# A gated graph layer: every matmul of the edge loop on half rows, in pairs on different PSUM banks

## The chip, the cores and the metric

One core of one Trainium2 chip. The metric is device time in microseconds of one execution; a run of the kernel before took 1510.84 us (median of 3, 1510.47 to 1515.82).

## The reference

For 106,250 edges (50,000 random pairs in both directions, and a loop at each node), sorted by destination, and 6,250 nodes with 256 features:

```
ei   = concat(x[src], edge_attr)                 # 256 + 64 features
core = relu(ei @ W1 + b1) @ W2 + b2              # 256 features
gate = sigmoid(ei @ Wg + bg)
agg  = segment_sum(gate * core, dst)
out  = layernorm(agg + x) * gamma + beta
y    = layernorm(x + out)                        # no scale, no offset
```

All arrays are fp32.

## The kernel before, in words

A first stage multiplies each node's row with W1 and Wg once, adds the biases (DVE, L685) and stores a table of 6,250 x 512 in HBM. The last stage does the two layer norms over the nodes. Between them lies the edge loop, which this document is about.

The loop goes over 208 quads of 512 edges (four tiles of 128). POOL gathers a quad's table rows by indirect DMA, four instructions of 128 rows each (L883), into a ring of six buffers. PE multiplies in fp32r, with operands split into a high and a low part, so that a product takes three matmuls (high-high, high-low, low-high). For quad q the order on PE is:

- transposes (L554): eight, gathered rows (left half, for W1) into the hidden bank pair `ps_h`, [feature, edge];
- front: 12 matmuls that add the edge attributes' part to `ps_h` (L569) and 12 for the gate, `ps_g` (L578). Edge attributes have 64 features, so these have 64 rows each and run in pairs, one pair member on array rows 0 to 63, the other on 64 to 127, each into its own bank;
- segment sum of quad q-3 (L603): eight matmuls with a 0/1 selection matrix `sel` add the messages into a window of 128 nodes, `ps_sum`;
- core of quad q-1 (L589): 24 matmuls with W2 into `ps_c`.

ACT and DVE empty and fill the banks. ACT's written order in the cycle of quad q: seed `ps_c` with the bias b2 for core q-1 (L414, once DVE has read message q-2 out of it), hidden high of q (ReLU, L440), every third cycle the window's sum (L429), message high of q-2 (L421), gate of q (sigmoid, L450), seed `ps_g` with the gathered right half of q+1 (L408). DVE's: message q-2 (core times gate, L695), edge high of q+1 (L708), selection of q-2 (L719), edge low of q+1 (L712), hidden low of q (L725), message low of q-2 (L699). Each engine executes its own list in order and waits on counting semaphores. POOL adds a window's sum to the node sums in HBM by indirect DMA (L896) each third quad.

`ps_h`, `ps_g` and `ps_c` have two banks each and one copy only: a bank is written again when it has been read. The matmuls accumulate onto what ACT has seeded.

Of the kernel before, what the change touches and what calls it, by code (L numbers as in the profile page):

```python
# [58 lines left out]
def gnn_program(nc, xT, x, src_t, dst_t, dst, eaT, w1, b1, w2, b2, wg, bg, gamma, beta, ident_d, iota_d, out):  # L59
# [3 lines left out]
    with ExitStack() as ctx:  # L63
# [3 lines left out]
        def sem(name):  # L67
            return ctx.enter_context(nc.semaphore(name))
# [6 lines left out]
        ps_h = ps_hb[:].rearrange("p a (c e) -> p a c e", c=2)  # L75
        ps_g = ps_gb[:].rearrange("p a (t f) -> p (a t) f", t=2)
# [108 lines left out]
        ea_hi_done = sem("ea_hi_done")  # L185
        ea_lo_done = sem("ea_lo_done")
        gathered = [sem(f"gathered{i}") for i in range(RING)]
        h_ready = sem("h_ready")
        g_ready = sem("g_ready")
        hhi_done = sem("hhi_done")  # L190
        hlo_done = sem("hlo_done")
# [57 lines left out]
        def pass_start(eng, ps):  # L249

            eng.wait_ge(pass_open, ps + 1)
# [131 lines left out]
        def _(act):  # L383
# [24 lines left out]
                nc.scalar.activation(ps_g, gat[:, i, :, H:], ACT.Copy).then_inc(g_seeded, 1)  # L408

            def seed_core(q, first=False):  # L410
                if not first:

                    act.wait_ge(msg_done, q)
                nc.scalar.activation(ps_c, b2_b[:], ACT.Copy).then_inc(c_seeded, 1)  # L414

            def msg_high(q, first=False):
                act.wait_ge(msg_done, q + 1)
                if not first:

                    act.wait_ge(seg_done, q)  # L420
                nc.scalar.activation(m_hi[:], msg[:], ACT.Copy).then_inc(mhi_done, 1)  # L421
# [9 lines left out]
            def act_cycle(ps, b, i, n=2 * RING, last=False):  # L431

                q = ps * QUADS + (b * RING + i)
                if n >= 1:
                    seed_core(q - 1, first=n == 1)
                act.wait_ge(h_ready, q + 1)
                if n >= 2:

                    act.wait_ge(core_ready, q - 1)
                nc.scalar.activation(h_hi[:, i % 2], ps_h, ACT.Relu).then_inc(hhi_done, 1)  # L440
                if n >= RING - 1 and i % QPG == QPG - 1:

                    copy_sum(q - QPG, ps * WINS + (b * 2 + i // QPG - 1), (i // QPG + 1) % 2, first=n < RING + QPG)
                if n >= 2:
                    msg_high(q - 2, first=n == 2)
                act.wait_ge(g_ready, q + 1)
                if n >= 2:

                    act.wait_ge(msg_done, q - 1)
                nc.scalar.activation(gate[:, i % 2], ps_g, ACT.Sigmoid).then_inc(gate_done, 1)  # L450
                if not last:

                    act.wait_ge(gate_done, q + 1)
                    seed_gate(ps, b, i + 1)
# [60 lines left out]
        def _(pe):  # L515
# [29 lines left out]
            def transpose_gathered(ps, b, i, q, first=False):  # L545

                if not first:

                    pe.wait_ge(hlo_done, q)
                pe.wait_ge(gathered[i], (ps * USES[i] + b) * 64 + 64)  # L550
                for t in range(TPQ):
                    for c in range(2):

                        nc.tensor.matmul(ps_h[:, t // 2, c, (t % 2) * P:(t % 2 + 1) * P].bitcast(F32R),  # L554
                                         gat[:, i, t, c * P:(c + 1) * P].bitcast(F32R), ident_r[:],
                                         start=(t % 2 == 0 and c == 0), stop=False, is_transpose=True,
                                         skip_group_check=True)
# [3 lines left out]
            def front(q, p):  # L561

                pe.wait_ge(ea_lo_done, q + 1)
                for c in range(2):
                    for n, (ea, w) in enumerate(TERMS):
                        for half in range(2):

                            rows = slice(half * DE, half * DE + DE)
                            mm = nc.tensor.matmul(ps_h[:, half, c, :], w[rows, c * P:(c + 1) * P], ea[rows, p, :],  # L569
                                                  start=False, stop=(c == 1 and n == 2), skip_group_check=True)  # L570
                mm.then_inc(h_ready, 1)

                pe.wait_ge(g_seeded, q + 1)
                for t in range(2):
                    for n, (ea, w) in enumerate(TERMS):
                        for half in range(2):
                            rows = slice(half * DE, half * DE + DE)
                            mm = nc.tensor.matmul(ps_g[:, half * 2 + t, :], ea[rows, p, t * P:(t + 1) * P], w[rows, H:],  # L578
                                                  start=False, stop=(n == 2), skip_group_check=True)
                mm.then_inc(g_ready, 1)  # L580

            def core(q, p):

                pe.wait_ge(c_seeded, q + 1)
                pe.wait_ge(hlo_done, q + 1)
# [22 lines left out]
            def pe_cycle(ps, b, i, n=RING):  # L608

                q = ps * QUADS + (b * RING + i)  # L610
                transpose_gathered(ps, b, i, q, first=n == 0)
                front(q, i % 2)
                if n >= 3:
                    segment(q - 3, (i + 1) % 2, ps * WINS + (b * 2 + (i // QPG - 1)), i % QPG, first=n == 3)
                if n >= 1:
                    core(q - 1, (i + 1) % 2)


            pe.wait_ge(w_lo_done, 3)
            more = passes(pe)  # L620
            with pe.Fori(0, more + 1) as ps:
                pass_start(pe, ps)
                for i in range(RING):
                    pe_cycle(ps, 0, i, n=i)
                with pe.Fori(1, BLOCKS) as b:
                    for i in range(RING):
                        pe_cycle(ps, b, i)
                for i in range(TAIL):
                    pe_cycle(ps, BLOCKS, i)
                q = ps * QUADS + QUADS  # L630
                gc = ps * WINS + (WINS - 1)
                segment(q - 3, (QUADS - 3) % 2, gc - 1, 1)
                core(q - 1, (QUADS - 1) % 2)
                segment(q - 2, (QUADS - 2) % 2, gc - 1, 2)
                segment(q - 1, (QUADS - 1) % 2, gc, 0, last=True)

        @block.vector
        def _(dve):
# [49 lines left out]
            def message(q, p, first=False):  # L688

                dve.wait_ge(core_ready, q + 1)  # L690
                dve.wait_ge(gate_done, q + 1)
                if not first:

                    dve.wait_ge(mlo_done, q)
                nc.vector.tensor_tensor(msg[:], ps_c, gate[:, p], ALU.mult).then_inc(msg_done, 1)  # L695

            def msg_low(q):
                dve.wait_ge(mhi_done, q + 1)
# [22 lines left out]

            def hidden_low(q, p):

                dve.wait_ge(hhi_done, q + 1)
                nc.vector.scalar_tensor_tensor(out=h_lo[:, p], in0=ps_h, scalar=0.0, in1=h_hi[:, p].bitcast(F32),  # L725
                                               op0=ALU.max, op1=ALU.subtract).then_inc(hlo_done, 1)

            def dve_cycle(ps, b, i, n=RING, last=False):

# [233 lines left out]
```

## Time and profile before

| | |
|---|---|
| median of 3 runs | 1510.84 us |
| the profiled execution | 1509.43 us |
| its span (first to last instruction) | 1507.5 us |
| PE busy | 1380.0 us (92%) |
| DVE busy | 1134.7 us (75%) |
| ACT busy | 1132.1 us (75%) |
| POOL busy | 1050.5 us (70%) |
| mean busy share of the 16 DMA engines in the loop | about 0.75 |

Busy times are sums over the span; the loop fills it from about 109 to 1411 us. Matmuls are pipelined, their ends are modelled, and two of a pair run at once, so a rate is read from starts. "Idle before" names what ended an engine's idle time.

### The profile page before, as it was taken

The numbers are of one execution on the slowest core, as the hardware profiler recorded it, in microseconds if no ns is written. First come the engines' busy times: TensorE is split into PE (matmuls) and PEld (weight loads), VectorE is DVE, ScalarE is ACT, GpSimd is POOL, SyncE is SP. The second block draws the span as 40 slices with busy tenths as digits, with TensorE's granted clock in tenths as the row PEclk, the third lists the DMA queues.
The fourth block names the chain that finished last, engine by engine and source line by source line (L and its number), as shares of the span: only waits on it lengthen the run. The fifth ranks groups of instructions, "written<-read, shape, count | busy, mean of one in ns | idle before, by whom it ended". The sixth has DMA issues, their size and how long they took to land.

```text
span 1507.5 us, 37234 instructions
## 1 busy us (share of the span) xinstructions
PE 1380.0 (92%) x13612; PEld 1319.2 (88%) x13612; DVE 1134.7 (75%) x1649; ACT 1132.1 (75%) x1305; POOL 1050.5 (70%) x912
## 2 busy tenths in 40 slices
PE   6959999999999999999999999999999999999500
PEld 4749999999999999999999999999999999999500
DVE  4537777777777777777777777777777777777797
ACT  2118888888888888888888888888888888888478
POOL 1337777777777777777777777777777777777100
PEclk9979999999999999999999999999999999999855
DMA  8977777777777777777777777777777777778443
GB/s 286 339 229 219 196 196 195 195 195 196 196 195 197 196 195 196 195 196 195 195 196 195 196 196 195 195 195 195 196 195 195 196 196 196 195 196 275 152 155 138
DMA packets 125191, 303.44 MB, mean 201 GB/s; under 512 B 18924, under 2 KB 57286, under 8 KB 125045
## 3 DMA queue, kind: packets, MB, share of 16 engines
q0 software_dynamic: 76640, 227.34, 57.5%
q1 hardware_dynamic: 48229, 75.48, 16.3%
q10 hardware_dynamic: 288, 0.26, 0.1%
q8 instruction: 10, 0.16, 0.0%
q14 instruction: 24, 0.20, 0.0%
HBM read 274.48 MB, written 34.93 MB: 205 GB/s over the span
## 4 chain that ended last, share of the span: by engine, by line
PE 89%; DVE 5%; DMA 3%; ACT 1%; POOL 1%; issue 1%; SPq 0%; ACTq 0%; DVEq 0%; POOLq 0%
PE ps_cb L589 39%; PE ps_sb L603 16%; PE ps_hb L569 12%; PE ps_gb L578 10%; PE ps_hb L554 9%; PE ps_hb L541 4%; DVE n_sum L820 1%; DVE n_sum L807 1%; DMA node_table<-n_sum 1%; DVE n_bn L783 1%; POOL gat L883 1%; DMA x_raw<-in_xT 1%; DMA node_sum<-win_sum,sum_idx 1%; DMA gat<-node_table,src_idx 0%; DVE n_x_late L852 0%
## 5 line engine op out<-in xcount | busy, mean ns | idle before, releaser
L883 POOL DMA_INDIRECT gat<-node_table,src_idx x832 | 906.8, 1090 | 273.8 <-issue 231.9
L589 PE MATMUL ps_cb<-w_hi,h_hi 128*128 128x256 f32 x1664 | 469.2, 282 | 1.4 <-ACT ps_cb L414 1.4
L589 PE MATMUL ps_cb<-w_hi,h_lo 128*128 128x256 f32 x1664 | 468.2, 281 | 0.0
L589 PE MATMUL ps_cb<-w_lo,h_hi 128*128 128x256 f32 x1664 | 468.1, 281 | 0.0
L725 DVE SCALAR_TENSOR_TENSOR h_lo<-ps_hb,h_hi 128x1024 fp32r<-128x1024 f32 x208 | 254.7, 1225 | 180.5 <-ACT h_hi L440 180.5
L414 ACT ACTIVATE ps_cb<-b_b 128x1024 f32<-128x1024 f32 x208 | 214.1, 1029 | 197.7 <-DVE msg L695 197.7
L695 DVE TENSOR_TENSOR msg<-ps_cb,gate 128x1024 f32<-128x1024 f32 x208 | 254.7, 1224 | 101.4 <-PE ps_cb L589 101.4
L589 PEld LDWEIGHTS ps_cb<-w_hi,h_hi 128*128 128x128 f32 x1664 | 313.4, 188 | 1.9 <-ACT ps_cb L414 1.8
L589 PEld LDWEIGHTS ps_cb<-w_lo,h_hi 128*128 128x128 f32 x1664 | 313.5, 188 | 0.0
L589 PEld LDWEIGHTS ps_cb<-w_hi,h_lo 128*128 128x128 f32 x1664 | 313.1, 188 | 0.0
L699 DVE TENSOR_TENSOR m_lo<-msg,m_hi 128x1024 fp32r<-128x1024 f32 x208 | 254.9, 1225 | 23.8 <-ACT m_hi L421 23.5
L408 ACT ACTIVATE ps_gb<-gat 128x1024 f32<-128x1024 f32 x208 | 214.3, 1030 | 53.7 <-DMA gat<-node_table,src_idx 32.8
L603 PE MATMUL ps_sb<-m_hi,sel 128*128 128x256 f32 x832 | 227.9, 307 | 2.9 <-DVE m_lo L699 2.9
L421 ACT ACTIVATE m_hi<-msg 128x1024 fp32r<-128x1024 f32 x208 | 220.1, 1058 | 12.7 <-PE ps_sb L603 1.1
L440 ACT ACTIVATE h_hi<-ps_hb 128x1024 fp32r<-128x1024 f32 x208 | 209.9, 1009 | 1.9 <-PE ps_hb L569 1.9
L450 ACT ACTIVATE gate<-ps_gb 128x1024 f32<-128x1024 f32 x208 | 210.5, 1012 | 0.0
L603 PE MATMUL ps_sb<-m_lo,sel 128*128 128x256 f32 x832 | 206.5, 281 | 0.0
L554 PE MATMUL ps_hb<-ident_r,gat 128*128 128x128 f32 x1664 | 167.2, 244 | 18.8 <-DMA gat<-node_table,src_idx 17.5
L603 PEld LDWEIGHTS ps_sb<-m_hi,sel 128*128 128x128 f32 x832 | 156.3, 188 | 30.6 <-issue 3.0
L554 PEld LDWEIGHTS ps_hb<-ident_r,gat 128*128 128x128 f32 x1664 | 158.7, 141 | 19.7 <-DMA gat<-node_table,src_idx 17.4
L603 PEld LDWEIGHTS ps_sb<-m_lo,sel 128*128 128x128 f32 x832 | 157.0, 189 | 0.0
L896 POOL DMA_INDIRECT node_sum<-win_sum,sum_idx x70 | 119.3, 1704 | 42.6 <-issue 20.1
(82 smaller groups left out, 1974.8 us busy)
## 6 DMA issues: line engine op xcount, KB each, us to landing
ea_raw<-in_eaT SPq DMA_DIRECT2D x138, 192.0 KB
gat<-node_table,src_idx POOLq DMA_INDIRECT x832
node_table<-n_sum SPq DMA_DIRECT2D x48, 256.0 KB, 6.6
n_sum<-node_sum SPq DMA_DIRECT2D x16, 384.0 KB, 3.7
out<-n_sum SPq DMA_DIRECT2D x16, 384.0 KB, 2.6
x_raw<-in_xT SPq DMA_DIRECT2D x6, 896.0 KB, 9.9
node_sum<-in_x SPq DMA_DIRECT2D x6, 896.0 KB
n_x<-in_x SPq DMA_DIRECT2D x8, 384.0 KB, 9.6
```

The source lines that it names most:

```text
L408: nc.scalar.activation(ps_g, gat[:, i, :, H:], ACT.Copy).then_inc(g_seeded, 1)
L414: nc.scalar.activation(ps_c, b2_b[:], ACT.Copy).then_inc(c_seeded, 1)
L421: nc.scalar.activation(m_hi[:], msg[:], ACT.Copy).then_inc(mhi_done, 1)
L440: nc.scalar.activation(h_hi[:, i % 2], ps_h, ACT.Relu).then_inc(hhi_done, 1)
L450: nc.scalar.activation(gate[:, i % 2], ps_g, ACT.Sigmoid).then_inc(gate_done, 1)
L554: nc.tensor.matmul(ps_h[:, t // 2, c, (t % 2) * P:(t % 2 + 1) * P].bitcast(F32R), gat[:, i, t, c * P:(c + 1) * P].bitcast(F32R), ident_r[: ...
L589: mm = nc.tensor.matmul(ps_c[:, t, :], a[:, p, t // 2, c, (t % 2) * P:(t % 2 + 1) * P], b[:, c, :], start=False, stop=(t % 2 == 1 and n == ...
L603: mm = nc.tensor.matmul(ps_sum, sel[:, p, t, :], m[:, t, :], start=(j == 0 and t == 0 and m is m_hi), stop=((j == QPG - 1 or last) and t = ...
L695: nc.vector.tensor_tensor(msg[:], ps_c, gate[:, p], ALU.mult).then_inc(msg_done, 1)
L699: nc.vector.tensor_tensor(m_lo[:], msg[:], m_hi[:].bitcast(F32), ALU.subtract).then_inc(mlo_done, 1)
L725: nc.vector.scalar_tensor_tensor(out=h_lo[:, p], in0=ps_h, scalar=0.0, in1=h_hi[:, p].bitcast(F32), op0=ALU.max, op1=ALU.subtract).then_in ...
L883: nc.gpsimd.indirect_dma_start(gat[:, i, t, :], None, node_table, bass.IndirectOffsetOnAxis(ap=src_idx[:, col:col + 1], axis=0)).then_inc( ...
```

## The change

Transposes, segment sum and core are cut into matmuls on 64 array rows as the front already was. In the steady cycle (`row_cycle`, from the fourth quad on, all but the last) PE alternates a matmul on rows 0 to 63 with one on rows 64 to 127, and the two of a pair write different banks: front against segment sum, front against front, the two halves of the core bank, the two halves of the hidden bank. Where the halves change banks, PE waits on its own semaphores (`seg_passed`, `core_passed`, `trans_passed`). The transposes of quad q+1 move from the start of the next cycle into and behind the core of q-1. ACT's seed of the core bank and hidden high, and DVE's message and hidden low, become two instructions each, one per bank. Left out below are the new semaphores and changed counts of waits (`msg_done` and `hlo_done` now count two per quad).

```diff
             def seed_core(q, first=False):
-                if not first:
-                    act.wait_ge(msg_done, q)
-                nc.scalar.activation(ps_c, b2_b[:], ACT.Copy).then_inc(c_seeded, 1)
+                for half in range(2):
+                    if not first:
+                        act.wait_ge(msg_done, q * 2 + (half - 1))
+                    nc.scalar.activation(ps_c[:, half * 2:half * 2 + 2, :], b2_b[:, half * 2:half * 2 + 2, :],
+                                         ACT.Copy).then_inc(c_seeded, 1)
+
+            def hidden_high(q, p):
+                act.wait_ge(h_first, q + 1)
+                nc.scalar.activation(h_hi[:, p, 0], ps_h[:, 0], ACT.Relu).then_inc(hhi_done, 1)
+                act.wait_ge(h_ready, q + 1)
+                nc.scalar.activation(h_hi[:, p, 1], ps_h[:, 1], ACT.Relu).then_inc(hhi_done, 1)
...
+            LO, HI = slice(0, DE), slice(DE, P)
+            def transpose_part(rows, i, t, c):
+                e = t % 2 * P + rows.start
+                return nc.tensor.matmul(ps_h[:, t // 2, c, e:e + DE].bitcast(F32R),
+                                        gat[rows, i, t, c * P:(c + 1) * P].bitcast(F32R), ident_r[rows, rows],
...
+            def segment_part(rows, p, k, j):
+                return nc.tensor.matmul(ps_sum, sel[rows, p, k // 2, :], (m_hi, m_lo)[k % 2][rows, k // 2, :],
...
+            def core_part(rows, p, bank, k):
+                t, c = k // 6, k // 3 % 2
+                a, w = ((h_hi, w2_hi), (h_hi, w2_lo), (h_lo, w2_hi))[k % 3]
+                return nc.tensor.matmul(ps_c[:, bank * 2 + t, :], a[rows, p, bank, c, t * P:(t + 1) * P], w[rows, c, :],
...
+            def row_cycle(ps, b, i, n):
+                q, p, o, j = ps * QUADS + (b * RING + i), i % 2, (i + 1) % 2, i % QPG
+                nb, ni = (b, i + 1) if i + 1 < RING else (b + 1, 0)
+                pe.wait_ge(ea_lo_done, q + 1)
...
+                pe.wait_ge(sel_ready, q - 2)
+                pe.wait_ge(mlo_done, q - 2)
+                for k in range(5):
+                    front_part(LO, p, k)
+                    segment_part(HI, o, k, j)
+                front_part(LO, p, 5).then_inc(h_first, 1)
+                segment_part(HI, o, 5, j)
+                pe.wait_ge(g_seeded, q + 1)
+                front_part(LO, p, 6)
+                segment_part(HI, o, 6, j)
+                front_part(LO, p, 7)
+                segment_part(HI, o, 7, j).then_inc(seg_passed, 1)
+                for k in range(4):
+                    front_part(LO, p, 8 + k)
+                    front_part(HI, p, k)
+                pe.wait_ge(seg_passed, ps * (QUADS - 4) + (b * RING + (i - 2)))
+                segment_part(LO, o, 0, j)
+                front_part(HI, p, 4)
+                segment_part(LO, o, 1, j)
+                front_part(HI, p, 5).then_inc(h_ready, 1)
+                for k in range(5):
+                    segment_part(LO, o, 2 + k, j)
+                    front_part(HI, p, 6 + k)
+                segment_part(LO, o, 7, j).then_inc(seg_done, 1)
+                front_part(HI, p, 11).then_inc(g_ready, 1)
+                pe.wait_ge(c_seeded, q * 2)
+                for k in range(11):
+                    core_part(LO, o, 0, k)
+                    core_part(HI, o, 1, k)
+                pe.wait_ge(hlo_done, q * 2 + 2)
+                pe.wait_ge(gathered[ni], (ps * USES[ni] + nb) * 64 + 64)
+                core_part(LO, o, 0, 11)
+                core_part(HI, o, 1, 11).then_inc(core_passed, 1)
+                for k in range(4):
+                    transpose_part(LO, ni, 2 + k // 2, k % 2)
+                    mm = transpose_part(HI, ni, k // 2, k % 2)
+                mm.then_inc(trans_passed, 1)
+                pe.wait_ge(core_passed, ps * (QUADS - 4) + (b * RING + (i - 2)))
+                for k in range(11):
+                    core_part(LO, o, 1, k)
+                    core_part(HI, o, 0, k)
+                pe.wait_ge(trans_passed, ps * (QUADS - 4) + (b * RING + (i - 2)))
+                core_part(LO, o, 1, 11)
+                core_part(HI, o, 0, 11).then_inc(core_ready, 1)
+                for k in range(4):
+                    transpose_part(LO, ni, k // 2, k % 2)
+                    transpose_part(HI, ni, 2 + k // 2, k % 2)
...
             def message(q, p, first=False):
...
-                nc.vector.tensor_tensor(msg[:], ps_c, gate[:, p], ALU.mult).then_inc(msg_done, 1)
+                for half in range(2):
+                    t = slice(half * 2, half * 2 + 2)
+                    nc.vector.tensor_tensor(msg[:, t, :], ps_c[:, t, :], gate[:, p, t, :], ALU.mult).then_inc(msg_done, 1)
...
             def hidden_low(q, p):
-                dve.wait_ge(hhi_done, q + 1)
-                nc.vector.scalar_tensor_tensor(out=h_lo[:, p], in0=ps_h, scalar=0.0, in1=h_hi[:, p].bitcast(F32),
-                                               op0=ALU.max, op1=ALU.subtract).then_inc(hlo_done, 1)
+                for half in range(2):
+                    dve.wait_ge(hhi_done, q * 2 + (half + 1))
+                    nc.vector.scalar_tensor_tensor(out=h_lo[:, p, half], in0=ps_h[:, half], scalar=0.0,
+                                                   in1=h_hi[:, p, half].bitcast(F32),
+                                                   op0=ALU.max, op1=ALU.subtract).then_inc(hlo_done, 1)
```

## Rows read from the trace of the kernel before

**Rows 1.** The page: busy time and share; the chain that ended last, by engine.
```profile
PE 1380.0 (92%) x13612; PEld 1319.2 (88%) x13612; DVE 1134.7 (75%) x1649; ACT 1132.1 (75%) x1305; POOL 1050.5 (70%) x912
...
PE 89%; DVE 5%; DMA 3%; ACT 1%; POOL 1%; issue 1%; SPq 0%; ACTq 0%; DVEq 0%; POOLq 0%
```

**Rows 2.** The waits: who waited for whom: us in total, times, longest.
```profile
ACT ps_cb L414 <- DVE msg L695: 197.7, 206, 2.1
DVE h_lo L725 <- ACT h_hi L440: 180.5, 208, 8.6
DVE msg L695 <- PE ps_cb L589: 101.4, 208, 1.0
```

**Rows 3.** Timeline of PE over one cycle: start us, duration us, instruction, count.
```profile
705.37 0.28 PE L589 MATMUL ps_cb<-w_hi,h_hi 128*128 128x256 f32 x1
...
708.21 0.80 PE L554 MATMUL ps_hb<-ident_r,gat 128*128 128x128 f32 x8
708.94 0.39 PE L569 MATMUL ps_hb<-ea_hi,we_hi 64*128 64x256 f32 x2
709.16 0.28 PE L569 MATMUL ps_hb<-ea_hi,we_lo 64*128 64x256 f32 x2
...
710.35 0.28 PE L578 MATMUL ps_gb<-we_hi,ea_lo 64*128 64x256 f32 x2
710.56 0.39 PE L603 MATMUL ps_sb<-m_hi,sel 128*128 128x256 f32 x1
710.78 0.28 PE L603 MATMUL ps_sb<-m_lo,sel 128*128 128x256 f32 x1
...
711.61 0.28 PE L589 MATMUL ps_cb<-w_hi,h_hi 128*128 128x256 f32 x1
```

**Rows 4.** Instructions on the hidden bank: min/median/max ns, first and last start us.
```profile
L554 PE MATMUL ps_hb<-ident_r,gat x1664: 222/249/368, 109.0 to 1403.2; 128*128 128x128 f32 x185
...
L685 DVE TENSOR_TENSOR n_sum<-ps_hb,bias_tab x49: 674/692/692, 18.0 to 92.1; 128x512 f32<-128x512 f32 x48, 106x512 f32<-106x512 f32 x1
```

**Rows 5.** Timeline of all engines from the last core matmul to hidden low.
```profile
701.84 0.28 PE L589 MATMUL ps_cb<-w_hi,h_lo 128*128 128x256 f32 x1
...
702.25 1.23 DVE L695 TENSOR_TENSOR msg<-ps_cb,gate 128x1024 f32<-128x1024 f32 x1 [0.63 <-PE ps_cb L589]
...
703.39 0.42 DVE L708 CAST ea_hi<-ea_raw 128x256 fp32r<-128x256 f32 x1
703.51 1.03 ACT L414 ACTIVATE ps_cb<-b_b 128x1024 f32<-128x1024 f32 x1 [1.17 <-DVE msg L695]
...
703.73 0.67 DVE L719 TENSOR_TENSOR sel<-iota_row,dst_rel 128x512 fp32r<-128x512 f32 x1
...
704.33 0.41 DVE L712 TENSOR_TENSOR ea_lo<-ea_raw,ea_hi 128x256 fp32r<-128x256 f32 x1
...
704.47 1.01 ACT L440 ACTIVATE h_hi<-ps_hb 128x1024 fp32r<-128x1024 f32 x1
...
705.52 1.23 DVE L725 SCALAR_TENSOR_TENSOR h_lo<-ps_hb,h_hi 128x1024 fp32r<-128x1024 f32 x1 [0.78 <-ACT h_hi L440]
```

**Rows 6.** Groups by line and form, ACT: count, busy us, mean ns, idle before.
```profile
L429 ACT ACTIVATE win_sum<-ps_sb 128x256 f32<-128x256 f32 x70 | 27.0, 386 | 20.1 <-PE ps_sb L603 20.0
```

**Rows 7.** Timeline of the loop's second cycle, with a wait of PE.
```profile
112.95 1.23 DVE L725 SCALAR_TENSOR_TENSOR h_lo<-ps_hb,h_hi 128x1024 fp32r<-128x1024 f32 x1 [8.58 <-ACT h_hi L440]
113.99 0.96 POOL L883 DMA_INDIRECT gat<-node_table,src_idx  x1 [0.30 <-issue]
...
114.23 0.54 PE L554 MATMUL ps_hb<-ident_r,gat 128*128 128x128 f32 x4 [1.31 <-DVE h_lo L725]
```

**Rows 8.** Timeline of DVE and POOL in the loop: message low, a gather, a sum.
```profile
700.40 1.23 DVE L699 TENSOR_TENSOR m_lo<-msg,m_hi 128x1024 fp32r<-128x1024 f32 x1
...
700.53 1.91 POOL L883 DMA_INDIRECT gat<-node_table,src_idx  x1 [0.30 <-issue]
...
710.63 1.72 POOL L896 DMA_INDIRECT node_sum<-win_sum,sum_idx  x1 [0.30 <-issue]
...
712.65 0.99 POOL L883 DMA_INDIRECT gat<-node_table,src_idx  x1 [0.30 <-issue]
```

More of the change, by code:

```diff
@@ L187, in gnn_program @@
         gathered = [sem(f"gathered{i}") for i in range(RING)]
+        h_first = sem("h_first")
         h_ready = sem("h_ready")
+        seg_passed = sem("seg_passed")
+        core_passed = sem("core_passed")
+        trans_passed = sem("trans_passed")
         g_ready = sem("g_ready")
@@ L410, in seed_core @@
             def seed_core(q, first=False):
-                if not first:
-                    act.wait_ge(msg_done, q)
-                nc.scalar.activation(ps_c, b2_b[:], ACT.Copy).then_inc(c_seeded, 1)
+                for half in range(2):
[8 more added lines that the diff above has]
+                nc.scalar.activation(h_hi[:, p, 1], ps_h[:, 1], ACT.Relu).then_inc(hhi_done, 1)
             def msg_high(q, first=False):
-                act.wait_ge(msg_done, q + 1)
+                act.wait_ge(msg_done, q * 2 + 2)
                 if not first:
@@ L435, in act_cycle @@
                     seed_core(q - 1, first=n == 1)
-                act.wait_ge(h_ready, q + 1)
                 if n >= 2:
                     act.wait_ge(core_ready, q - 1)
-                nc.scalar.activation(h_hi[:, i % 2], ps_h, ACT.Relu).then_inc(hhi_done, 1)
+                hidden_high(q, i % 2)
                 if n >= RING - 1 and i % QPG == QPG - 1:
@@ L447, in act_cycle @@
                 if n >= 2:
-                    act.wait_ge(msg_done, q - 1)
+                    act.wait_ge(msg_done, q * 2 - 2)
                 nc.scalar.activation(gate[:, i % 2], ps_g, ACT.Sigmoid).then_inc(gate_done, 1)
@@ L547, in transpose_gathered @@
                 if not first:
-                    pe.wait_ge(hlo_done, q)
+                    pe.wait_ge(hlo_done, q * 2)
                 pe.wait_ge(gathered[i], (ps * USES[i] + b) * 64 + 64)
@@ L570, in front @@
                                                   start=False, stop=(c == 1 and n == 2), skip_group_check=True)
+                            if half == 0 and c == 1 and n == 2:
+                                mm.then_inc(h_first, 1)
                 mm.then_inc(h_ready, 1)
@@ L582, in core @@
             def core(q, p):
-                pe.wait_ge(c_seeded, q + 1)
-                pe.wait_ge(hlo_done, q + 1)
+                pe.wait_ge(c_seeded, q * 2 + 2)
+                pe.wait_ge(hlo_done, q * 2 + 2)
                 for t in range(TPQ):
@@ L606, in segment @@
                 mm.then_inc(seg_done, 1)
-            def pe_cycle(ps, b, i, n=RING):
+            LO, HI = slice(0, DE), slice(DE, P)
[3 more added lines that the diff above has]
+                                        gat[rows, i, t, c * P:(c + 1) * P].bitcast(F32R), ident_r[rows, rows],
+                                        start=(t % 2 == 0 and c == 0 and (t // 2 == 0) == (rows == HI)), stop=False,
+                                        is_transpose=True, skip_group_check=True)
@@ new lines, in front_part @@
+            def front_part(rows, p, f):
+                half, (ea, w) = rows.start // DE, TERMS[f % 3]
+                if f < 6:
+                    c = f // 3
+                    return nc.tensor.matmul(ps_h[:, half, c, :], w[rows, c * P:(c + 1) * P], ea[rows, p, :],
+                                            start=False, stop=f == 5, skip_group_check=True)
+                t = f // 3 - 2
+                return nc.tensor.matmul(ps_g[:, half * 2 + t, :], ea[rows, p, t * P:(t + 1) * P], w[rows, H:],
+                                        start=False, stop=f % 3 == 2, skip_group_check=True)
@@ new lines, in segment_part @@
+            def segment_part(rows, p, k, j):
+                return nc.tensor.matmul(ps_sum, sel[rows, p, k // 2, :], (m_hi, m_lo)[k % 2][rows, k // 2, :],
+                                        start=(j == 0 and k == 0 and rows == HI),
+                                        stop=(j == QPG - 1 and k == 7 and rows == LO), skip_group_check=True)
+            def core_part(rows, p, bank, k):
+                t, c = k // 6, k // 3 % 2
+                a, w = ((h_hi, w2_hi), (h_hi, w2_lo), (h_lo, w2_hi))[k % 3]
+                return nc.tensor.matmul(ps_c[:, bank * 2 + t, :], a[rows, p, bank, c, t * P:(t + 1) * P], w[rows, c, :],
+                                        start=False, stop=(k == 11 and (bank == 1) == (rows == LO)), skip_group_check=True)
@@ new lines, in row_cycle @@
+            def row_cycle(ps, b, i, n):
+                q, p, o, j = ps * QUADS + (b * RING + i), i % 2, (i + 1) % 2, i % QPG
+                nb, ni = (b, i + 1) if i + 1 < RING else (b + 1, 0)
+                pe.wait_ge(ea_lo_done, q + 1)
+                if j == 0 and n != 3:
+                    pe.wait_ge(sum_copied, ps * WINS + (b * 2 + (i // QPG - 1)))
+                pe.wait_ge(sel_ready, q - 2)
[27 more added lines that the diff above has]
+                    core_part(HI, o, 1, k)
+                pe.wait_ge(hlo_done, q * 2 + 2)
+                pe.wait_ge(gathered[ni], (ps * USES[ni] + nb) * 64 + 64)
[15 more added lines that the diff above has]
+                    transpose_part(HI, ni, 2 + k // 2, k % 2)
@@ L610, in pe_cycle @@
+            def pe_cycle(ps, b, i, n=RING, last=False):
                 q = ps * QUADS + (b * RING + i)
-                transpose_gathered(ps, b, i, q, first=n == 0)
+                if n >= 3 and not last:
+                    row_cycle(ps, b, i, n)
+                    return
                 front(q, i % 2)
-                if n >= 3:
-                    segment(q - 3, (i + 1) % 2, ps * WINS + (b * 2 + (i // QPG - 1)), i % QPG, first=n == 3)
+                if last:
+                    segment(q - 3, (i + 1) % 2, ps * WINS + (b * 2 + (i // QPG - 1)), i % QPG)
@@ L615, in pe_cycle @@
                 if n >= 1:
                     core(q - 1, (i + 1) % 2)
+                if not last:
+                    transpose_gathered(ps, b, i + 1, q + 1)
             pe.wait_ge(w_lo_done, 3)
@@ L622, in _ @@
                 pass_start(pe, ps)
+                transpose_gathered(ps, 0, 0, ps * QUADS, first=True)
                 for i in range(RING):
@@ L628, in _ @@
                 for i in range(TAIL):
-                    pe_cycle(ps, BLOCKS, i)
+                    pe_cycle(ps, BLOCKS, i, last=i == TAIL - 1)
                 q = ps * QUADS + QUADS
```

## The prediction

> **What bounds the kernel now.** The page comes first. TensorE (PE) is busy for 92% of the span and carries 89% of the chain that ended last [rows 1]; DVE and ACT stand at 75%. The list of waits says the same from the other side: the long waits are ACT and DVE waiting, for each other or for PE [rows 2], about 0.96, 0.88 and 0.49 us in each of some 206 cycles. So before the change PE's stream is the limit and both evicting engines have 0.9 us of air or more in a cycle. The third view is PE's timeline over one cycle (one quad of 512 edges) [rows 3]; the reader is to measure the distance between starts there, not durations, since matmuls overlap. 24 core matmuls run from 705.37 to 708.21, 0.118 each. Eight transposes and what follows take 0.73 to 708.94. The half-row pairs of the front come every 0.119 too (709.16 to 710.35 in ten steps), so a pair of 64-row matmuls costs the same as one of 128 rows. The segment sum ends at 711.61. Sum 6.24; over the whole loop (first and last transpose, 208 quads) it is 6.25 [rows 4].
>
> **What the change takes from PE.** Three distances in that cycle are longer than a step: first to second front pair 0.22, last pair to first segment matmul 0.21, first to second segment matmul 0.22 [rows 3]. Against 0.12 that is 0.10 + 0.09 + 0.10. The eight transposes' starts span 0.80 less one duration of 0.25 [rows 3, 4], 0.08 apart, and the next pair comes 0.18 after the last of them: another 0.10. Each stands where the row height changes from 128 to 64 or back, 0.39 in all. With every matmul on 64 rows these go.
>
> What it adds: 8 segment, 24 core and 8 transpose matmuls become twice as many half-row ones, in pairs. 20 pairs of front and segment and 24 of core at 0.1185 are 5.21. A transpose pair streams 64 columns where one streamed 128: between half of today's 0.09 (0.73 / 8) and all of it, 0.045 to 0.09; I take 0.075, nearer to the row, as the weight load keeps its 128 columns. Eight make 0.60. PE alone would need 5.81. Three new waits of PE on its own semaphores (banks that the two halves swap) are added to that. An engine starts 0.41 after the start of the last matmul that it waits for (701.84 to 702.25 [rows 5]). For the segment swap five steps (0.59) lie between, so it costs 0 to 0.1; for the core swap only a step and four transpose pairs (0.42), and the load behind it then starts on an empty array (0.10, as in the switches): about 0.09. PE's stream: 5.9 to 6.0.
>
> **What the change adds on ACT and DVE.** Seeding the core bank, hidden high, message and hidden low are cut in two. The nearest DVE row for 512 elements out of PSUM is 0.692 (the table stage [rows 4]), against 1.23 for 1024; on ACT 256 elements take 0.386 [rows 6] and 1024 take 1.01 to 1.03, so 512 lie at 0.60. A following instruction starts 0.08 (DVE) or 0.07 (ACT) before the end of the one ahead [rows 5], so two halves occupy 1.22 where one took 1.15, and 1.07 where it was 0.96. Each engine gains about 0.15 to 0.2 a cycle, inside its air of 0.9: by itself nothing.
>
> **The step that decides.** The transposes of quad q+1 move from ahead of the front into the core of quad q-1, and they overwrite the hidden bank, so PE now waits for hidden low of q at the twelfth core pair. ACT runs in its written order: seeds of core q-1, then hidden high of q. That ties both bank sets into one ring. Zero is the start of the last core pair of q-2:
> - message, half 0 at 0.41, half 1 at 1.02 (0.61 on), its end 1.71;
> - seed, half 0 at 1.13; half 1 0.03 after message's end (703.48 to 703.51 [rows 5]), 1.74;
> - hidden high, half 0 at 2.27, half 1 at 2.80 (0.53 steps), end 3.40;
> - DVE meanwhile: edge high 1.63, selection 1.97 and edge low 2.57 by the distances of 703.39, 703.73 and 704.33 [rows 5], free at 2.90. Hidden low half 0 at 2.90 (also 2.87 + 0.03 from ACT), half 1 at 3.51, end 4.20;
> - PE: 0.05 after DVE's end, the one place where it waited for hidden low (112.95 + 1.23 = 114.18, PE at 114.23 [rows 7]): 4.25. PE would have been there at 0.12 + 0.30 + 31 x 0.1185 = 4.09, so it stands 0.16 and restarts empty: 4.35;
> - the core swap: 4.35 + 0.41 + 0.10 = 4.86 (by its stream 4.77), and eleven steps on, 6.16, is the last core pair of q-1.
>
> So the ring takes 6.16, more than PE's stream. What is late next: ACT's other instructions (hidden sum, message high, gate, gate seed) end near 6.4 (6.7 where a window's sum is copied) and its next seed is due at 7.29; message low ends at 5.6 against the next message at 6.57. They stay off the path. Row-form cycles number 208 less the first three and the last: 204. 204 x (6.25 - 6.16) = 18 us from the profiled execution's own 1509.4: **1491 us**. The median of the runs is 1.4 us above that execution.
>
> The Trainium skill has a rule against this change: TensorEngine Tiling (Array Packing), section Performance Considerations, PSUM Bottleneck: tiling speeds up TensorE, not the emptying of PSUM, which can become the limit. The ring above, 4.2 of it evictions, is that in this kernel's rows; where the rule held to the full and the cycle did not shorten at all is the second rival.
>
> **Rivals.**
> - *PE's stream sets the cycle* (0.15). If the halves hand over earlier than I have it (0.16 less in the ring brings PE there in time), a cycle is 5.9 to 6.0 and the time 1509.4 - 204 x 0.30 = 1448. For it: each term is small and the ring exceeds the stream by 0.2. Against it: POOL. Its descriptor work needs 12 gathers at 1.26 and one sum at 2.02 per three quads [rows 7, 8], 17.1 or 5.7 a quad, with delays on top.
> - *The ring just equals the old cycle* (0.20). Half-eviction or hand-over terms larger by 0.09 in sum, of 14 terms: 6.25, and 1509. For it: the terms sit at their rows, none has reserve. Against it: they are measured, not guessed, except ACT's half.
> - *The ring is dearer* (0.15): slower. Place: the twelfth core pair and the core swap behind it, where PE runs dry twice a cycle; before the change PE never ran dry in the loop, so no row prices it there. From 0.05 (the early wait [rows 7]) up to 0.30 each, the longest issue gap of any engine in these rows (POOL's [rows 7]). From 0.09 more than I have, the change loses; at 0.25 more the cycle is 6.41 and the time 1542.
> - *The gathers become the bound* (0.08): slower. A gather that starts while message low runs on DVE takes 1.91 instead of 0.96 and ends 0.81 after message low does (700.40 + 1.23 = 701.63; 700.53 + 1.91 = 702.44 [rows 8]). Five gather steps are 6.3, about the cycle, so starts keep their places against message low. Were they to spread evenly, the mean delay by the three instructions of this kind (message low, selection, edge low) would be (1.23² + 0.67² + 0.41²) / (2 x 6.16) = 0.17, times 13 is 2.2: 19.3 per three quads, 6.44 each, 1509.4 + 204 x 0.19 = 1548. It decides from the cycle at which PE outruns POOL.
>
> **How the numbers follow.** My case (cycle 6.08 to 6.22, so 1475 to 1503) has 0.42. Half a per cent, 7.5 us, is about what a measurement of this kernel can tell from no change. Faster: 0.42 + 0.15 = 0.57; the same: 0.20; slower: 0.15 + 0.08 = 0.23. The range leaves out the quicker part of the first rival and the dearer part of the last two, about 0.1 each side: 1455 to 1530.
>
> **What would show it.** Right: PE's steps stay at 0.118 through core, segment and front with no 0.22 distances; PE's only stops are before the twelfth core pair, released by hidden low, and before the second core half; the chain of waits shares its length between PE, DVE and ACT; the two halves of message and hidden low last 0.69; ACT's stop before the first seed half stays near 0.9. Wrong: core pairs further apart than 0.12 (then pairs don't run side by side), a wait of PE or ACT for the gathers, or stops of PE above 0.4 a cycle.

## The result, and the profile after

The changed kernel takes 1495.85 us (median; 1495.05 to 1496.42) where the kernel before took 1513.16 (four runs, 1510.47 to 1515.82): ratio 0.9895, 95% interval 0.9875 to 0.9916. One run of the changed kernel, 2143.03 us at a mean granted clock of 0.556, is left out of this. The profiled execution took 1496.42, so against the 1509.4 of the profile before it is 13 us less; 1491 had been forecast. Against the 1510.3 to 1510.8 that the kernel before took beside the experiments it is 15 us.

The page (busy time; below it the chain that ended last):

```profile
PE 1365.2 (91%) x21772; PEld 1316.0 (88%) x21772; DVE 1153.8 (77%) x2065; ACT 1156.4 (77%) x1721; POOL 1037.2 (69%) x912
...
PE 78%; POOL 8%; DVE 5%; issue 4%; DMA 3%; ACT 1%; POOLq 0%; SPq 0%; ACTq 0%; DVEq 0%
```

Beside [rows 1]: PE has 8,160 matmuls more and is busy for 15 us less, DVE and ACT each carry about 20 us more, and POOL's share of the chain has gone from 1% to 8% (the chain's stretch from 1222 to 1380 us; it starts from one wait of PE for a gather, 0.8 us at the end of the loop, and follows POOL's unbroken row of gathers back). That row does not set the pace: from the end of a quad's last gather on POOL to PE's first transpose of it lie 6.0 to 7.4 us throughout the loop, and mostly 2.9 to 3.9 in the two versions below in which PE does wait for gathers. No engine here is full, yet the time fell by little; so the page alone does not say what the limit is now. The waits do (us in total, times, longest):

```profile
DVE msg L807 <- PE ps_cb L652: 195.8, 204, 1.6
ACT ps_cb L419 <- DVE msg L807: 178.4, 197, 1.6
...
PEld ps_cb L652 <- issue: 20.8, 100, 0.3
...
DVE h_lo L838 <- ACT h_hi L424: 12.3, 3, 8.2
```

DVE waited 180 us for ACT ahead of hidden low before [rows 2]; that is gone (12.3, of which 8.2 is one wait), because DVE now reaches hidden low only 0.13 before ACT has finished hidden high half 0 (worked out below, at ring_longer). In its place DVE waits about twice as long for PE ahead of message. ACT still waits 0.9 us a cycle for message.

PE's timeline over one cycle (start, duration). The reader is to measure distances between starts again, as in [rows 3]; front and segment matmuls of the same step stand on two lines, with starts 0.02 apart:

```profile
702.81 0.29 PE L652 MATMUL ps_cb<-w_hi,h_lo 64*128 64x256 f32 x2
702.93 0.44 PE L626 MATMUL ps_hb<-ident_r,gat 64*128 64x64 f32 x8
703.19 0.38 PE L644 MATMUL ps_sb<-m_hi,sel 64*128 64x256 f32 x1
...
703.41 0.28 PE L644 MATMUL ps_sb<-m_lo,sel 64*128 64x256 f32 x1
...
704.12 0.28 PE L644 MATMUL ps_sb<-m_lo,sel 64*128 64x256 f32 x1
704.14 0.28 PE L639 MATMUL ps_gb<-we_lo,ea_hi 64*128 64x256 f32 x1
704.24 0.28 PE L636 MATMUL ps_hb<-ea_hi,we_hi 64*128 64x256 f32 x1
...
705.58 0.28 PE L644 MATMUL ps_sb<-m_lo,sel 64*128 64x256 f32 x1
705.69 0.29 PE L652 MATMUL ps_cb<-w_hi,h_hi 64*128 64x256 f32 x2
...
706.88 0.28 PE L652 MATMUL ps_cb<-w_lo,h_hi 64*128 64x256 f32 x2
707.15 0.39 PE L652 MATMUL ps_cb<-w_hi,h_lo 64*128 64x256 f32 x2
707.37 0.43 PE L626 MATMUL ps_hb<-ident_r,gat 64*128 64x64 f32 x8
707.63 0.39 PE L652 MATMUL ps_cb<-w_hi,h_hi 64*128 64x256 f32 x2
707.86 0.28 PE L652 MATMUL ps_cb<-w_lo,h_hi 64*128 64x256 f32 x2
...
709.04 0.28 PE L652 MATMUL ps_cb<-w_hi,h_lo 64*128 64x256 f32 x2
```

From last core pair to last core pair it is 6.23 here (702.81 to 709.04); over six cycles the mean is 6.18 (6.25 before). Between segment and front there is no longer distance any more (704.12 to 704.24). But behind each block of four transpose pairs the first step is still 0.22 (703.19 to 703.41, 707.63 to 707.86), and the twelfth core pair comes 0.27 behind the eleventh (706.88 to 707.15). DVE in the same cycle:

```profile
703.24 1.29 DVE L807 TENSOR_TENSOR msg<-ps_cb,gate 128x512 f32<-128x512 f32 x2 [0.88 <-PE ps_cb L652]
704.45 0.28 DVE L820 CAST ea_hi<-ea_raw 128x256 fp32r<-128x256 f32 x1
704.65 0.68 DVE L831 TENSOR_TENSOR sel<-iota_row,dst_rel 128x512 fp32r<-128x512 f32 x1
705.25 0.42 DVE L824 TENSOR_TENSOR ea_lo<-ea_raw,ea_hi 128x256 fp32r<-128x256 f32 x1
705.72 1.29 DVE L838 SCALAR_TENSOR_TENSOR h_lo<-ps_hb,h_hi 128x512 fp32r<-128x512 f32 x2
```

Hidden low ends at 705.72 + 1.29 = 707.01 and the twelfth pair starts at 707.15: PE's stop stands where the ring closes. ACT between the two:

```profile
703.97 1.20 ACT L419 ACTIVATE ps_cb<-b_b 128x512 f32<-128x512 f32 x2 [0.74 <-DVE msg L807]
705.10 0.59 ACT L424 ACTIVATE h_hi<-ps_hb 128x512 fp32r<-128x512 f32 x1
705.58 0.59 ACT L426 ACTIVATE h_hi<-ps_hb 128x512 fp32r<-128x512 f32 x1
```

The chain message, seed, hidden high, hidden low, twelfth pair can be followed through these rows, starting from PE's last core pair at 702.81.

### The profile page after: what moved, and what is told of

It is laid out like the page before. It is cut to its first block, busy times and chain, and to the rows that moved or that the text cites. A ratio compares the mean times of both kernels' runs of the same rounds, so it can differ in the third digit from the quotient of the medians.

```text
span 1494.6 us, 54833 instructions
## 1 busy us (share of the span) xinstructions
PE 1365.2 (91%) x21772; PEld 1316.0 (88%) x21772; DVE 1153.8 (77%) x2065; ACT 1156.4 (77%) x1721; POOL 1037.2 (69%) x912
## 4 chain that ended last, share of the span: by engine, by line
PE 78%; POOL 8%; DVE 5%; issue 4%; DMA 3%; ACT 1%; POOLq 0%; SPq 0%; ACTq 0%; DVEq 0%
PE ps_cb L652 37%; PE ps_sb L644 12%; PE ps_hb L636 9%; PE ps_gb L639 8%; POOL gat L997 7%; PE ps_hb L626 6%; PE ps_hb L552 4%; DMA node_table<-n_sum 1%; DVE n_sum L934 1%; DVE n_sum L921 1%; POOL node_sum L1010 1%; DVE n_bn L897 1%; PE ps_cb L602 1%; DMA gat<-node_table,src_idx 1%; DMA x_raw<-in_xT 1%
## 5 line engine op out<-in xcount | busy, mean ns | idle before, releaser
L652 PE MATMUL ps_cb<-w_hi,h_lo 64*128 64x256 f32 x3264 | 494.8, 292 | 2.2 <-DMA gat<-node_table,src_idx 0.8
L652 PE MATMUL ps_cb<-w_hi,h_hi 64*128 64x256 f32 x3264 | 495.7, 291 | 0.0
L652 PE MATMUL ps_cb<-w_lo,h_hi 64*128 64x256 f32 x3264 | 474.7, 278 | 0.0
L644 PE MATMUL ps_sb<-m_hi,sel 64*128 64x256 f32 x1632 | 424.6, 291 | 0.0
L644 PE MATMUL ps_sb<-m_lo,sel 64*128 64x256 f32 x1632 | 404.1, 278 | 0.0
L419 ACT ACTIVATE ps_cb<-b_b 128x512 f32<-128x512 f32 x416 | 249.3, 602 | 187.4 <-DVE msg L807 178.4
L652 PEld LDWEIGHTS ps_cb<-w_hi,h_lo 64*128 64x128 f32 x3264 | 319.9, 185 | 32.4 <-issue 20.8
L652 PEld LDWEIGHTS ps_cb<-w_lo,h_hi 64*128 64x128 f32 x3264 | 323.1, 185 | 0.0
L652 PEld LDWEIGHTS ps_cb<-w_hi,h_hi 64*128 64x128 f32 x3264 | 321.9, 185 | 0.0
L644 PEld LDWEIGHTS ps_sb<-m_lo,sel 64*128 64x128 f32 x1632 | 302.9, 186 | 0.0
L644 PEld LDWEIGHTS ps_sb<-m_hi,sel 64*128 64x128 f32 x1632 | 302.1, 185 | 0.0
L838 DVE SCALAR_TENSOR_TENSOR h_lo<-ps_hb,h_hi 128x512 fp32r<-128x512 f32 x416 | 268.1, 686 | 21.4 <-ACT h_hi L424 12.3
```

The costliest lines, as they stand in the source:

```text
L419: nc.scalar.activation(ps_c[:, half * 2:half * 2 + 2, :], b2_b[:, half * 2:half * 2 + 2, :], ACT.Copy).then_inc(c_seeded, 1)
L644: return nc.tensor.matmul(ps_sum, sel[rows, p, k // 2, :], (m_hi, m_lo)[k % 2][rows, k // 2, :], start=(j == 0 and k == 0 and rows == HI), ...
L652: return nc.tensor.matmul(ps_c[:, bank * 2 + t, :], a[rows, p, bank, c, t * P:(t + 1) * P], w[rows, c, :], start=False, stop=(k == 11 and ...
L838: nc.vector.scalar_tensor_tensor(out=h_lo[:, p, half], in0=ps_h[:, half], scalar=0.0, in1=h_hi[:, p, half].bitcast(F32), op0=ALU.max, op1= ...
```

## The experiments

Each ran three rounds beside the kernel before, which took 1510.3 to 1510.8 in them. "The ring" is the theory of the prediction; the others are its rivals.

**Does the ring set the cycle?** The same DVE instruction of 0.42 us, whose result nobody uses, once inside the ring and once behind it:

```
ring_longer                                   ring_untouched
+ if n >= 2:                                    hidden_low(q, p)
+     nc.vector.tensor_tensor(scr[:],           (message low)
+         b2_b[:, 0, :], b2_b[:, 1, :],       + if n >= 2:
+         ALU.subtract)                       +     nc.vector.tensor_tensor(scr[:], ...)
  hidden_low(q, p)
```

> The changed kernel with one extra DVE instruction (subtraction of two constant 128x256 tiles into a scratch tile nobody reads) in each cycle, just ahead of hidden low, that is on the ring; its price by the edge-low instruction is 0.41 us, 0.33 until the next one starts. Ring theory: DVE reaches hidden low 0.33 later, so the cycle grows by 0.3 to 0.35 in each of 204 cycles, 60 to 70 us over the changed kernel, 1555 to 1567 us, and the stop of PE before the twelfth core pair grows by the same. Rival (PE's stream or POOL's descriptors set the cycle): DVE has some 0.9 us of idle time a cycle, so within 5 us of the changed kernel.

> The changed kernel with the same extra DVE instruction, but behind message low, the last of DVE's cycle, off the ring. Ring theory: DVE waits 0.9 to 1.1 us for PE before the next message, so the 0.33 is absorbed: within 5 us of the changed kernel. Rival (what counts is DVE's total work or its clashes with POOL's descriptor writing): the same loss as with the instruction on the ring, 20 us or more.

Behind the ring: 1495.13, nothing (ratio to before 0.9897, 0.9879 to 0.9914). Inside it: 1536.21 (1.0168, 1.015 to 1.0186), 40 us more than the changed kernel. DVE and PE with the longer ring:

```profile
704.29 0.41 DVE L825 TENSOR_TENSOR ea_lo<-ea_raw,ea_hi 128x256 fp32r<-128x256 f32 x1
704.63 0.42 DVE L858 TENSOR_TENSOR scr<-b_b 128x256 f32<-128x256 f32 x1
704.96 1.28 DVE L839 SCALAR_TENSOR_TENSOR h_lo<-ps_hb,h_hi 128x512 fp32r<-128x512 f32 x2
```

```profile
705.89 0.30 PE L653 MATMUL ps_cb<-w_lo,h_hi 64*128 64x256 f32 x2
706.39 0.39 PE L653 MATMUL ps_cb<-w_hi,h_lo 64*128 64x256 f32 x2 [0.19 <-DVE h_lo L839]
```

PE's step before the twelfth pair is now 0.50, released by hidden low, and DVE carries 43% of the chain that ended last. So work on DVE costs only where the ring passes. The size was off: the instruction occupies 0.33 (704.63 to 704.96) and the cycle grew by 0.20. In the changed kernel's DVE rows above, hidden low could have started 0.34 behind edge low, as scr does here, at 705.59; it started at 705.72, 0.03 after ACT's hidden high half 0 (705.10 + 0.59). The first 0.13 of added work fell into that gap, and what was left of it, 0.20, is what the cycle grew by.

**Does a shorter ring shorten the cycle?** First DVE's selection, which stands in the ring, was moved behind hidden low; then, besides, ACT's order was changed so that hidden high half 0 no longer waits for seed half 1:

```
ring_short_dve                 ring_short_both: the same, and on ACT
- select(...) ahead of         - seed_core(q-1);  hidden_high(q)
  ea_low                       + for half in range(2):
+ select(...) behind           +     seed_half(q-1, half)
  hidden_low                   +     hidden_half(q, i % 2, half)
                                 (waits left out)
```

> The changed kernel with DVE's selection moved from ahead of edge low to behind hidden low, nothing else. Ring theory: DVE is ready for hidden low 0.6 earlier, hidden low is then bound by ACT alone, 0.13 earlier (3.39 in place of 3.52 from the last core pair); PE's stop before the twelfth core pair shrinks by that, cycle 6.05 to 6.10, 17 to 27 us under the changed kernel (1469 to 1479). Rival, PE's own stream is already the limit: no change within 5 us. Rival, POOL: once the cycle falls under about 6.1 the gathers fall behind and PE waits for them at that same pair: no gain or a loss up to 40 us.

> As the kernel with selection moved, and ACT's order is seed half 0, hidden high half 0, seed half 1, hidden high half 1. Ring theory: hidden low ends 0.23 earlier than in the changed kernel, before PE gets to the twelfth core pair (4.15 from the last core pair), so that stop goes to zero and PE's stream sets the cycle: 5.95 to 6.0, 37 to 48 us under the changed kernel (1448 to 1459). Rival POOL: 17.1 us of descriptor work per three quads at the least and clashes with message low on top; PE stops there with the gathers as releaser, and the time is above 1465. Rival, PE's stream is the limit already: no change within 5 us.

The first is a miss with the wrong sign: 1525.99 (1.0101, 1.0083 to 1.0119), 30 us slower than the changed kernel. The second takes 1507.67 (0.9981, 0.9971 to 0.9991). Both fail in the same place. The chain that ended last and PE's waits in the first:

```profile
POOL 62%; issue 21%; PE 7%; DVE 5%; DMA 3%; POOLq 1%; ACT 1%; SPq 0%; ACTq 0%; DVEq 0%
```

```profile
DVE h_lo L838 <- ACT h_hi L424: 95.3, 203, 8.3
...
PE ps_cb L652 <- DMA gat<-node_table,src_idx: 28.9, 64, 4.0
PEld ps_cb L652 <- DMA gat<-node_table,src_idx: 24.9, 46, 4.2
```

DVE now came early and waited in every cycle for ACT's hidden high (95.3 us, 203 times): the ring had two strands, ACT's was already the later one by the 0.13 above, and cutting the DVE strand alone shortened nothing (hidden low ends 4.18 after the last core pair in both kernels, and the cycles without a wait for a gather take 6.11 to 6.27, as they do in the changed kernel). And PE waited for gathers 64 times, where it does so once in the changed kernel's loop. DVE and POOL at the place where selection now lies:

```profile
704.90 0.68 DVE L831 TENSOR_TENSOR sel<-iota_row,dst_rel 128x512 fp32r<-128x512 f32 x1
705.50 1.22 DVE L811 TENSOR_TENSOR m_lo<-msg,m_hi 128x1024 fp32r<-128x1024 f32 x1
```

```profile
703.67 0.99 POOL L997 DMA_INDIRECT gat<-node_table,src_idx  x1 [0.31 <-issue]
704.96 1.44 POOL L997 DMA_INDIRECT gat<-node_table,src_idx  x1 [0.30 <-issue]
```

A gather that starts while selection or message low runs ends 0.82 after that instruction does (704.90 + 0.68 = 705.58; 704.96 + 1.44 = 706.40), as message low already showed before [rows 8]. A gather that is held adds up to 0.96 on POOL (1.91 for 0.95). In the changed kernel's loop a quarter of the gathers last over 1.2, but none over 1.49, and the mean is 1.08. With selection and message low one behind the other (704.90 to 706.72) they last up to 1.94, in the mean 1.11. With four gathers a cycle that is 0.14, and the mean cycle is 0.13 longer than in the changed kernel (6.32 for 6.18). So the gathers run in step with DVE's blocks, and the moved selection changed at which places they meet them; this is read from the rows and was not tested by itself. In ring_short_both both strands were cut, and of 197 cycles 132 took 5.98 to 6.06, with no stop at the twelfth pair. 62 took 6.36 and more; PE waits for gathers 57 times in this run. So the ring was shorter and POOL took its place.

**Are the long DVE blocks what holds POOL?** ring_short_both with message low in four pieces and selection in two, so that a gather is held only for the rest of a short piece:

```
- nc.vector.tensor_tensor(m_lo[:], msg[:], m_hi[:], ...)
+ for t in range(TPQ):
+     nc.vector.tensor_tensor(m_lo[:, t, :], msg[:, t, :], m_hi[:, t, :], ...)
  (selection likewise, for t in (0, 2): sel[:, p, t:t + 2])
```

> The kernel with both engines' order changed (ring cut), where message low is now four DVE instructions of 256 elements and the selection two of 256. Theory: there POOL's gathers set the pace, because a gather that starts while a two-operand DVE instruction on SBUF runs waits for that instruction's end; with pieces of 0.41 in place of 1.22 and 0.68 the mean delay of one descriptor instruction falls from about 0.17 to 0.07 us, 17.1 + 13 x 0.07 = 18.0 us per three quads, so PE's stops for gathers nearly vanish and the cycle comes near the 6.02 that the undisturbed cycles already have: 6.02 to 6.08, 1462 to 1476 us. Rival (gathers slow for DMA bandwidth or for their own length): the same 1507 as without the pieces.

1471.67 (0.9739, 0.9721 to 0.9757): the best kernel of this case, 2.6% under the one before, although DVE does the same work in more instructions. Its chain, its gathers, and PE around the twelfth core pair:

```profile
PE 89%; DVE 5%; DMA 3%; SPq 1%; ACT 1%; issue 1%; POOL 0%; DVEq 0%; ACTq 0%; POOLq 0%
```

```profile
702.39 0.95 POOL L1011 DMA_INDIRECT gat<-node_table,src_idx  x1 [0.30 <-issue]
703.65 1.05 POOL L1011 DMA_INDIRECT gat<-node_table,src_idx  x1 [0.31 <-issue]
```

```profile
706.06 0.28 PE L662 MATMUL ps_cb<-w_lo,h_hi 64*128 64x256 f32 x2
706.18 0.28 PE L662 MATMUL ps_cb<-w_hi,h_lo 64*128 64x256 f32 x2
706.30 0.43 PE L636 MATMUL ps_hb<-ident_r,gat 64*128 64x64 f32 x8
706.56 0.39 PE L662 MATMUL ps_cb<-w_hi,h_hi 64*128 64x256 f32 x2
706.78 0.28 PE L662 MATMUL ps_cb<-w_lo,h_hi 64*128 64x256 f32 x2
```

The twelfth pair comes 0.12 after the eleventh: the stop is gone, and PE's own stream is the limit, at 5.99 to 6.06 a cycle in five cycles of six. The sixth, always at the same place of the loop, takes 6.16 to 6.22, and message starts 0.1 later there; why is open. The gathers last 1.00 in the mean and 1.24 at most, against 1.09 and 1.82 in ring_short_both.

The Trainium skill (SBUF — State Buffer, Who interferes with whom) has a rule for this: a DVE instruction with two inputs in SBUF contends with a GpSimd instruction that reads SBUF. The trace agrees: message low, selection and edge low (two SBUF inputs) hold a gather that starts beside them (here up to 1.23, 1.24 and 1.18), while message and hidden low, with one input in PSUM, do not (0.99 at most).

**Would the short pieces alone have done it?** The changed kernel with the pieces, the ring left as it was:

> The changed kernel as it is, with message low in four and selection in two pieces, the ring not cut. Ring theory: the ring is the limit and POOL keeps up anyway; the selection's second piece costs 0.08 on DVE ahead of hidden low, where there is 0.13 of air: within 5 us of the changed kernel (1495). Rival (the clash of POOL and DVE is already the limit in the changed kernel): 15 us or more faster.

1505.80 (0.996, 0.9946 to 0.9973), 10 us slower than the changed kernel where no change was expected: a miss by 5 us. It does answer the question, since freeing POOL gained nothing: POOL was not the limit of the changed kernel, the ring was. POOL now runs ahead until the buffers of the gathers are full:

```profile
POOL gat L1001 <- PE ps_hb L636: 74.4, 67, 1.4
```

The loss lies in the ring, in two parts. In one cycle of six (33 of 194, none in the changed kernel) message itself starts 0.10 later, as in short_ring_short_blocks; why is open. In the others hidden low starts 2.92 after the last core pair in the mean, in place of 2.89: selection in two pieces is 0.1 longer, and edge high lasts up to 0.53 where it lasted 0.28. Edge high lasts 0.28 in all 37 cycles in which no gather runs beside it, and most of the long ones end 0.11 after a gather's end. That the gathers stretch it is read from this and was not tested by itself.

**Which half of the change pays?** The changed matmuls with whole evictions, and the kernel before with split ones:

```
half_rows_whole_evictions              split_evictions_only (kernel before)
- for half in range(2):                - activation(ps_c, b2_b[:])
-     activation(ps_c[:, half ...])    + for half in range(2):
+ activation(ps_c, b2_b[:])            +     activation(ps_c[:, half ...])
  (hidden high, message, hidden low likewise in both)
```

> The changed kernel with its matmuls as they are, but seed, hidden high, message and hidden low as one instruction each again. Ring theory: message 1.23, seed 0.96 until hidden high starts, 1.01, hidden low 1.23 follow each other with nothing overlapped: hidden low ends at 4.92 in place of 4.20 after the last core pair, cycle 6.9, 1510 + 0.65 x 204 = 1635 to 1650. Rival (PE's stream sets the cycle): 1495, and half as many fixed costs on ACT and DVE.

> The kernel before, full-row matmuls in their old order, with only the four evictions in two instructions each. Theory: PE's stream of 6.25 is the limit there and ACT and DVE have 0.9 us of air or more: within 5 us of the kernel before. Rival (evictions limited the kernel before, and splitting them is what the change gains): 10 us or more faster.

Whole evictions: 1644.17 (1.0884, 1.0866 to 1.0903). The ring is then 6.90 long, and PE stands at the twelfth pair for hidden low in every cycle:

```profile
ACT ps_cb L418 <- DVE msg L802: 384.5, 207, 2.0
DVE msg L802 <- PE ps_cb L649: 256.5, 204, 1.3
...
PE ps_cb L649 <- DVE h_lo L832: 138.4, 204, 0.8
```

Split evictions alone: 1509.78 (0.9998, 0.9985 to 1.001), nothing. So the half rows need the split, and the split pays nothing where no ring passes through the evictions. No run takes the half rows apart from the transposes' new place; what PE gains by each is read from its rows alone.

**What does a bank swap cost without cover?** short_ring_short_blocks, with the four transpose pairs moved from between the core halves to behind the fourth pair of the second half:

```
  core_part(..., 11).then_inc(core_passed, 1)
- (4 transpose pairs)
  pe.wait_ge(core_passed, ...)
+ (core pairs 0 to 3 of the second half, then the 4 transpose pairs)
  (PE's waits for hidden low and the gathers move along, ahead of pair 3)
```

> The kernel with the ring cut and short DVE pieces, where the first four transpose pairs stand behind the fourth pair of the second core half instead of between the two halves; nothing lies under PE's wait for its own matmuls there. Prediction's price: 0.41 from a matmul's start to the release and 0.10 for the restart, so the step between the halves is 0.50 in place of 0.40 with the transposes in it, and the transposes' own 0.28 comes on top elsewhere: cycle 6.02 + 0.10 + 0.28 = 6.40, 78 us over the kernel it starts from, 1540 to 1560. Rival (the wait costs nothing, since PE takes its loads ahead): within 10 us of that kernel's 1472.

1534.66 (1.0158, 1.0133 to 1.0182), 63 us more; the cycle 6.32 to 6.34, one in six 6.42 to 6.45. PE's wait for itself, and the swap:

```profile
PEld ps_cb L662 <- PE ps_cb L662: 54.2, 204, 0.3
```

```profile
703.43 0.28 PE L662 MATMUL ps_cb<-w_hi,h_lo 64*128 64x256 f32 x2
703.77 0.39 PE L662 MATMUL ps_cb<-w_hi,h_hi 64*128 64x256 f32 x2
704.00 0.28 PE L662 MATMUL ps_cb<-w_lo,h_hi 64*128 64x256 f32 x2
```

0.34 from start to start and then 0.23, where two steps took 0.24: 0.33 a cycle, 67 us in 204. It is 5 us below the expected range, because PE hears its own semaphore after 0.34, not 0.41.

## Why the prediction was right

Right in kind and nearly in size: 1495.9 for 1491, with the ring as the limit. Its timetable against the changed kernel, from the last core pair of q-2 (medians over the loop's cycles):

| | forecast | measured |
|---|---|---|
| message, halves | 0.41, 1.02 | 0.42, 1.03 |
| seed, halves | 1.13, 1.74 | 1.14, 1.74 |
| hidden high, halves | 2.27, 2.80 | 2.28, 2.76 |
| DVE free for hidden low | 2.90 | 2.77 |
| hidden low, halves | 2.90, 3.51 | 2.89, 3.50 |
| hidden low ends | 4.20 | 4.18 |
| PE's twelfth pair | 4.25, and 0.10 to restart | 4.23 in half the cycles, 4.32 to 4.38 in the other |
| last core pair of q-1 | 6.16 | 6.18 (mean) |

- *Evictions.* The halves last 0.69 on DVE (686 ns, 416 of them) and 0.60 on ACT, as taken; ACT's stop ahead of the first seed is 178.4 / 197 = 0.91, as forecast. ring_longer, ring_untouched and half_rows_whole_evictions show that the ring they stand in sets the time.
- *DVE free at 2.90.* It was free at 2.77: from edge high to selection it takes 0.20 (704.45 to 704.65), where the forecast had the 0.34 of the kernel before. This cost nothing, because ACT's strand, which the forecast had at the same 2.90, came when it was forecast.
- *The 0.39 of row-height switches "go".* This step failed in size. The distances between front and segment went. Those behind transposes stayed at 0.10 too much, twice a cycle, although everything now has 64 rows. They belong to transposes followed by matmuls, not to the row height. A transpose pair takes 0.065 (0.26 per four) instead of 0.075, which gives back 0.08. Together PE's stream is 44 x 0.1185 + 8 x 0.065 + 2 x 0.10 = 5.93, against 5.81 forecast before the swaps. The 6.01 that five cycles of six take in short_ring_short_blocks is some 0.07 above this sum: ten steps of its first core half take 1.25, and 1.19 in the changed kernel; why is open.
- *The swaps cost 0.09.* They cost nothing in the changed kernel: release takes 0.34, and the step and four transpose pairs between the halves 0.48 (707.15 to 707.63). What the forecast added here, it lacked behind the transposes, so the sum still held; that is luck. swap_uncovered shows the full price, 0.33.
- *Restart at the twelfth pair.* PE starts 0.055 after hidden low ends in 97 cycles, 0.145 in 66 and 0.199 in 33, always at the same places in the loop's block of six. The forecast had 0.05 and 0.10 in all. PE's stream alone would have brought it there at 4.16, not at 4.09, so its stop is 0.14 in the mean, and 0.26 had been forecast. The trace shows why. In the 97 the wait for the gather is done 1.1 to 1.2 ahead, and the weight load itself waits for hidden low. In the late ones a register instruction at the line of the gather's wait waits for hidden low, and only behind it (0.05 in the 66, 0.10 in the 33) comes the weight load:

```profile
L695 PEldq FUSED_REGOPS  x102: 50/50/103, 132.2 to 1374.6; - x102
```

  It is worth 0.05 of the mean cycle; all that lies between forecast and result is 5 us in 204 cycles, 0.025.
- *The chain would be shared by PE, DVE and ACT.* It was not (PE 78%, DVE 5%): PE misses hidden low by so little that the profile puts most of the way to PE's own order.
- *Rivals.* "PE's stream sets the cycle" needs a shorter ring, and with that (short_ring_short_blocks) PE is the limit at 5.99 to 6.06 in most cycles, where 5.9 to 6.0 was written. "The gathers become the bound" got 0.08 and was undervalued: it was worked out with gathers spread evenly, a mean delay of 0.17, but they run in step with DVE (0.13 in the changed kernel), and an edit of DVE's order can break that step. It lies right behind the ring: two versions with other orders fell to it, at 1508 and 1526.

## What to carry to other kernels

Where a buffer has one copy and the engines run in written orders, follow one value through all its hand-overs until it comes back to the same buffer: that loop is a limit of its own, although no engine in it is full, and a faster engine gains only down to it. Test it by adding the same instruction inside and outside the loop; and before cutting an instruction out of it, look for a second strand that arrives at the same time. When a cycle gets shorter, look next at engines that run in step with their neighbour by the places of the blocks alone.

## What was not expected of the hardware

- A gather on POOL that meets a DVE instruction with both inputs in SBUF is held until 0.82 after that instruction's end. The same DVE work in pieces let POOL go (gathers of 1.24 at most in place of 1.82), and with the shorter ring that was 36 us.
- Matmuls behind a block of transposes lose 0.10 with no change of row height (0.22 for a step of 0.12).
- PE waiting for a semaphore of its own is released 0.34 after the start of the matmul that sets it; another engine starts 0.41 after it.
